# Every engine's work in a new order, in a kernel that runs four graph layers over sixteen graphs

## The edit

All tables of orders are replaced; the pieces and their waits stay. Of the steady tables, of POOL's drain and of SP's steady table the diff is:

```diff
 PE_ORDER = order("""
-    attn.V.4@1 attn.V.5@1 attn.V.6@1 mid.V.7 attn.S.0 attn.S.1 late.agg.0 late.agg.1 mid.turn_ctx.0 late.agg.2
-    attn.S.2 attn.S.3 attn.S.4 late.agg.3 mid.turn_back.0 late.rel.0 attn.S.5 mid.wo.0 late.agg.4 late.agg.5 attn.S.6
-    attn.S.7 attn.S.8 late.rel.1 next.proj.0 late.agg.6 late.agg.7 attn.S.9 attn.S.10 late.rel.2 mid.turn_z.0
-    attn.S.11 late.rel.3 attn.S.12 mid.ff1.0 next.proj.1 attn.S.13 attn.S.14 mid.ff1.1 attn.S.15 mid.ff1.2 mid.ff1.3
-    attn.S.16 attn.S.17 attn.M.0 next.proj.2 mid.ff2.0 mid.ff2.1 mid.ff2.2 mid.ff2.3 attn.T.0 attn.S.18 attn.T.1
-    late.turn_y3.0 attn.S.19 late.near1.0 late.near1.1 attn.S.20 attn.T.2 attn.S.21 late.root.0 late.near_w.0 attn.T.3
-    attn.T.4 attn.T.5 attn.S.22 attn.V.0 attn.T.6 attn.S.23 attn.S.24 late.turn_h1.0 attn.T.7 attn.S.25 late.near2.0
-    attn.T.8 attn.T.9 mid.turn_y1.0 attn.S.26 attn.T.10 attn.S.27 mid.gat_right.0 mid.gat_h.0 attn.S.28 attn.T.11
-    mid.gat_h.1 late.near2.1 late.near2.2 attn.S.29 attn.S.30 late.root.1 attn.T.12 attn.T.13 attn.S.31 late.near_w.1
-    attn.T.14 attn.T.15 attn.M.1 attn.V.1 attn.V.2 mid.gat_turn.0 mid.gat_turn.1 attn.V.3 mid.gat_turn.2
-    mid.gat_turn.3 attn.T.16 attn.T.17 attn.T.18 mid.gat_sum.0 attn.T.19 attn.T.20 attn.T.21 mid.gat_sum.1 attn.T.22
-    attn.T.23 attn.T.24 attn.T.25 mid.gat_sum.2 mid.gat_sum.3 attn.T.26 attn.T.27 attn.T.28 attn.T.29 attn.T.30
-    attn.T.31
+    attn.S.0 attn.S.1 attn.S.2 late.agg.0 late.agg.1 mid.turn_ctx.0 attn.S.3 late.agg.2 late.agg.3 mid.turn_back.0
+    late.rel.0 attn.S.4 attn.S.5 mid.wo.0 late.agg.4 attn.S.6 late.agg.5 attn.S.7 attn.S.8 late.rel.1 late.agg.6
+    attn.S.9 late.agg.7 next.proj.0 attn.S.10 attn.S.11 attn.S.12 late.rel.2 mid.turn_z.0 next.proj.1 late.rel.3
+    attn.S.13 mid.ff1.0 mid.ff1.1 attn.S.14 attn.S.15 mid.ff1.2 mid.ff1.3 attn.S.16 attn.S.17 attn.M.0 next.proj.2
+    mid.ff2.0 mid.ff2.1 mid.ff2.2 mid.ff2.3 attn.T.0 attn.S.18 attn.T.1 late.turn_y3.0 attn.S.19 late.near1.0
+    late.near1.1 attn.S.20 attn.T.2 attn.S.21 late.root.0 late.near_w.0 attn.T.3 attn.T.4 attn.T.5 attn.S.22 attn.V.0
+    attn.T.6 attn.S.23 attn.S.24 late.turn_h1.0 attn.T.7 attn.S.25 late.near2.0 attn.T.8 attn.T.9 mid.turn_y1.0
+    attn.S.26 attn.T.10 attn.S.27 mid.gat_right.0 mid.gat_h.0 attn.S.28 attn.T.11 mid.gat_h.1 late.near2.1 attn.S.29
+    late.near2.2 attn.S.30 attn.T.12 late.root.1 attn.T.13 attn.S.31 late.near_w.1 attn.T.14 attn.T.15 attn.M.1
+    attn.V.1 attn.V.2 mid.gat_turn.0 mid.gat_turn.1 attn.V.3 mid.gat_turn.2 mid.gat_turn.3 attn.T.16 attn.T.17
+    attn.T.18 mid.gat_sum.0 attn.T.19 attn.T.20 mid.gat_sum.1 attn.T.21 mid.gat_sum.2 attn.T.22 attn.T.23 attn.T.24
+    attn.T.25 mid.gat_sum.3 attn.T.26 attn.T.27 attn.T.28 attn.T.29 attn.T.30 attn.T.31 attn.V.4 attn.V.5 attn.V.6
+    mid.V.7@0
 """)
...
 ACT_ORDER = order("""
-    mid.z.0@2 mid.ff1.0@2 next.proj.1@0 mid.ff1.1@2 mid.ff1.2@2 mid.ff1.3@2 attn.M.0@1 late.degree.0@3 late.high.0@3
-    attn.T.0@1 attn.T.1@1 late.y3.0@3 late.near.0@3 next.proj.2@0 attn.T.2@1 attn.T.3@1 attn.T.4@1 attn.T.5@1
-    late.elu.0@3 attn.T.6@1 late.part.0@3 attn.T.7@1 attn.T.8@1 attn.T.9@1 mid.y1.0@2 attn.T.10@1 late.part.1@3
-    late.h1.0@3 mid.h.0@2 mid.leaky.0@2 attn.T.11@1 mid.h.1@2 mid.leaky.1@2 mid.leaky.2@2 mid.leaky.3@2
+    next.proj.0@0 mid.z.0@2 mid.ff1.0@2 mid.ff1.1@2 next.proj.1@0 mid.ff1.2@2 mid.ff1.3@2 late.high.0@3 attn.M.0@1
+    next.proj.2@0 late.degree.0@3 attn.T.0@1 attn.T.1@1 late.y3.0@3 late.near.0@3 attn.T.2@1 attn.T.3@1 attn.T.4@1
+    attn.T.5@1 late.elu.0@3 attn.T.6@1 late.part.0@3 late.h1.0@3 attn.T.7@1 attn.T.8@1 attn.T.9@1 mid.y1.0@2
+    attn.T.10@1 late.part.1@3 mid.h.0@2 mid.leaky.0@2 attn.T.11@1 mid.h.1@2 mid.leaky.1@2 mid.leaky.2@2 mid.leaky.3@2
     mid.gat_top.0@2 late.near.1@3 attn.T.12@1 attn.T.13@1 mid.gat_exp.0@2 mid.gat_exp.1@2 mid.gat_exp.2@2
-    mid.gat_exp.3@2 attn.T.14@1 attn.T.15@1 attn.M.1@1 mid.gat_turn.0@2 mid.gat_turn.1@2 attn.C.0@1 mid.gat_turn.2@2
-    mid.gat_turn.3@2 late.elu.1@3 attn.T.16@1 attn.T.17@1 attn.T.18@1 attn.T.19@1 attn.T.20@1 attn.T.21@1 attn.T.22@1
-    attn.T.23@1 attn.T.24@1 attn.T.25@1 attn.T.26@1 attn.T.27@1 attn.T.28@1 attn.T.29@1 attn.T.30@1 attn.T.31@1
-    mid.high.0@2 mid.C.1 late.agg.0 mid.back.0 late.agg.1 late.agg.2 late.agg.3 next.proj.0
+    mid.gat_exp.3@2 attn.M.1@1 attn.T.14@1 attn.T.15@1 late.elu.1@3 mid.gat_turn.0@2 mid.gat_turn.1@2 attn.C.0@1
+    mid.gat_turn.2@2 mid.gat_turn.3@2 attn.T.16@1 attn.T.17@1 attn.T.18@1 attn.T.19@1 attn.T.20@1 attn.T.21@1
+    attn.T.22@1 attn.T.23@1 attn.T.24@1 attn.T.25@1 attn.T.26@1 attn.T.27@1 attn.T.28@1 attn.T.29@1 attn.T.30@1
+    attn.T.31@1 mid.high.0@2 mid.C.1 late.agg.0 mid.back.0 late.agg.1 late.agg.2 late.agg.3
 """)
...
 DVE_ORDER = order("""
-    attn.S.11@1 late.resid.0@3 attn.S.12@1 attn.S.13@1 attn.S.14@1 attn.S.15@1 next.proj.1@0 late.stats.0@3
-    late.moments.0@3 attn.S.16@1 attn.S.17@1 late.apply.0@3 late.degree.0@3 late.low.0@3 mid.resid.1@2 mid.stats.1@2
-    mid.moments.1@2 attn.S.18@1 attn.S.19@1 mid.apply.1@2 attn.S.20@1 attn.S.21@1 late.root.0@3 late.pre.0@3
-    mid.stats.2@2 attn.S.22@1 late.elu.0@3 mid.moments.2@2 attn.S.23@1 attn.S.24@1 mid.apply.2@2 attn.S.25@1
-    late.part.0@3 attn.S.26@1 attn.S.27@1 late.part.1@3 mid.gat_max.0@2 mid.gat_max.1@2 attn.S.28@1 mid.gat_max.2@2
-    mid.gat_max.3@2 attn.S.29@1 mid.gat_top.0@2 attn.S.30@1 attn.S.31@1 next.barred.0@0 late.rel_mask.0 late.is_one.0
-    late.rel_mask.1 late.root.1@3 late.pre.1@3 late.elu.1@3 next.barred.1@0 late.resid.1@3 mid.gat_inv.0@2
-    attn.no_edge.0@1 late.stats.1@3 mid.resid.3@2 mid.stats.3@2 mid.moments.3@2 mid.apply.3@2 late.moments.1@3
-    mid.low.0@2 next.barred.2@0 attn.S.0 attn.S.1 mid.ctx.0 late.rel_mask.2 attn.S.2 attn.S.3 attn.S.4 late.rel_mask.3
-    late.apply.1@3 attn.S.5 mid.resid.0 mid.stats.0 mid.moments.0 attn.S.6 attn.S.7 mid.apply.0 attn.S.8 attn.S.9
-    next.proj.0 attn.S.10
+    mid.apply.0@2 next.proj.0@0 attn.S.10@1 attn.S.11@1 attn.S.12@1 late.resid.0@3 late.stats.0@3 attn.S.13@1
+    late.moments.0@3 attn.S.14@1 attn.S.15@1 next.proj.1@0 late.apply.0@3 attn.S.16@1 late.low.0@3 attn.S.17@1
+    mid.resid.1@2 mid.stats.1@2 mid.moments.1@2 attn.S.18@1 late.degree.0@3 attn.S.19@1 mid.apply.1@2 attn.S.20@1
+    attn.S.21@1 late.root.0@3 late.pre.0@3 mid.stats.2@2 attn.S.22@1 late.elu.0@3 mid.moments.2@2 attn.S.23@1
+    attn.S.24@1 mid.apply.2@2 attn.S.25@1 late.part.0@3 attn.S.26@1 attn.S.27@1 late.part.1@3 mid.gat_max.0@2
+    mid.gat_max.1@2 mid.gat_max.2@2 attn.S.28@1 mid.gat_max.3@2 attn.S.29@1 mid.gat_top.0@2 attn.S.30@1 late.root.1@3
+    attn.S.31@1 late.pre.1@3 next.barred.0@0 mid.gat_inv.0@2 next.barred.1@0 late.elu.1@3 late.rel_mask.0
+    late.rel_mask.1 late.resid.1@3 late.stats.1@3 late.is_one.0 mid.resid.3@2 mid.stats.3@2 mid.moments.3@2
+    next.barred.2@0 attn.no_edge.0@1 mid.apply.3@2 late.moments.1@3 mid.low.0@2 attn.S.0 attn.S.1 mid.ctx.0
+    late.apply.1@3 attn.S.2 late.rel_mask.2 late.rel_mask.3 attn.S.3 attn.S.4 attn.S.5 mid.resid.0 mid.stats.0
+    attn.S.6 mid.moments.0 attn.S.7 attn.S.8 attn.S.9
 """)
...
 POOL_ORDER = order("""
-    mid.y2.0@3 mid.rstd.0@2 mid.x1.0@2 late.rstd.0@3 mid.rstd.1@2 mid.y1.0@2 mid.rstd.2@2 mid.rstd.3@2 late.rstd.1@3
-    next.adj.0 next.adj.1 mid.x.0
+    next.adj.0 next.adj.1 mid.x.0 mid.y2.0@2 mid.rstd.0 mid.x1.0 late.rstd.0 mid.rstd.1 mid.y1.0 mid.rstd.2 mid.rstd.3
+    late.rstd.1
 """)
...
 POOL_DRAIN = order("""
-    mid.y2.0@12 mid.rstd.0@13 mid.x1.0@13 late.rstd.0@12 mid.rstd.1@13 mid.y1.0@13 mid.rstd.2@13 mid.rstd.3@13
-    late.rstd.1@12 mid.x.0@14 mid.y2.0@13 mid.rstd.0@14 mid.x1.0@14 late.rstd.0@13 mid.rstd.1@14 mid.y1.0@14
-    mid.rstd.2@14 mid.rstd.3@14 mid.y2.0@14 late.rstd.1@13 mid.x.0@15 mid.rstd.0@15 mid.x1.0@15 late.rstd.0@14
-    mid.rstd.1@15 mid.y1.0@15 mid.rstd.2@15 mid.rstd.3@15 late.rstd.1@14 mid.y2.0@15 late.rstd.0@15 late.rstd.1@15
+    mid.x.0@14 mid.y2.0@13 mid.rstd.0@14 mid.x1.0@14 late.rstd.0@13 mid.rstd.1@14 mid.y1.0@14 mid.rstd.2@14
+    late.rstd.1@13 mid.x.0@15 mid.rstd.3@14 mid.y2.0@14 mid.rstd.0@15 mid.x1.0@15 late.rstd.0@14 mid.rstd.1@15
+    mid.y1.0@15 mid.rstd.2@15 mid.rstd.3@15 late.rstd.1@14 mid.y2.0@15 late.rstd.0@15 late.rstd.1@15
 """)
...
 SP_ORDER = order("""
-    next.xT.0 next.bounce.0@0 next.bounce.1@0 attn.x.0@1 attn.M.1@1 next.pack.0@0 late.store.0@3 attn.pack.1 attn.M.0
+    attn.M.0@1 next.bounce.0@0 attn.M.1@1 next.xT.0 next.bounce.1@0 next.pack.0@0 attn.pack.1 late.store.0@3 attn.x.0
 """)
...
```

301 lines of the change are left out of this document (151 added, 150 removed).

## The computation

```
x = layernorm(x + L0(x, adj))   # 8-head attention masked by adj | adj^T | eye, Wo, layernorm, relu FFN 512, layernorm
x = layernorm(x + L1(x, adj))   # graph attention: softmax over j of leaky_relu(h a_l + h a_r) where adj > 0, times h = x W
x = layernorm(x + L2(x, adj))   # sum over 4 relations r of (adj == r) @ x @ W_r, plus a bias
x = layernorm(x + L3(x, adj))   # twice: elu(x W_root + b + (adj == 1)^T x / degree @ W_near)
```

## Where the time went without the edit

| | |
|---|---|
| median of 3 runs | 1299.09 us (1297.57 to 1299.68) |
| the profiled execution | 1296.46 us |
| its span, first to last instruction | 1294.5 us |
| PE busy | 1195.2 us (92%) |
| DVE busy | 968.8 us (75%) |
| ACT busy | 701.0 us (54%) |
| POOL busy | 284.7 us (22%) |
| mean granted clock of PE | 0.970 |

### Its profile

One profiled execution on the slowest core, in us unless ns is written; L12 is line 12 of the kernel. 1 busy time (PEld: TensorE's weight loads), 2 busy tenths in 40 slices (PEclk: granted clock), 3 DMA queues, 4 the chain that ended last, 5 costly groups with the idle time before them and its releaser, 6 DMA issues. The chain is left out here.

```text
span 1294.5 us, 20372 instructions
## 1 busy us (share of the span) xinstructions
PE 1195.2 (92%) x6790; PEld 738.0 (57%) x6790; DVE 968.8 (75%) x3018; ACT 701.0 (54%) x1412; POOL 284.7 (22%) x346
## 2 busy tenths in 40 slices
PE   3999999999999999999999999999999999999764
PEld 1445665656656565665656565565656656666542
DVE  3657496978879686887979788797868788795534
ACT  1245566483736647383754737375573837466422
POOL 3102130403131130313123021312303131222210
PEclk9999999999999999999999999999999999999887
DMA  8640513524251342525144252414325141400000
GB/s 203 146 67 25 99 50 50 107 34 86 58 87 50 58 99 34 98 49 84 50 62 95 34 114 41 76 50 66 90 38 119 34 74 42 82 2 1 9 9 9
DMA packets 42920, 83.38 MB, mean 64 GB/s; under 512 B 7104, under 2 KB 7744, under 8 KB 42688
## 3 DMA queue, kind: packets, MB, share of 16 engines
q1 hardware_dynamic: 38208, 65.31, 24.5%
q0 software_dynamic: 4608, 16.78, 7.7%
HBM read 77.60 MB, written 20.97 MB: 76 GB/s over the span
## 5 line engine op out<-in xcount | busy, mean ns | idle before, releaser
L1047 DVE CUSTOM_DVE_ANT_0 ring<-ring,barred 128x512 f32<-128x512 f32 x512 | 346.2, 705 | 69.2 <-PE ring L662 60.1
L889 ACT ACTIVATE probs<-ring 128x512 f32<-128x512 f32 x512 | 277.9, 597 | 134.1 <-PE ring L680 132.7
L662 PE MATMUL ring<-k_pack,q_pack 65*128 65x512 f32 x512 | 251.5, 540 | 44.1 <-DVE maxima L1047 35.3
L678 PE MATMUL ring<-q_pack,k_pack 66*128 66x512 f32 x512 | 245.1, 524 | 3.8 <-DMA q_pack<-shift 2.5
L680 PE MATMUL ring<-barred,ident 128*128 128x512 bf16 x512 | 204.4, 399 | 0.0
L1255 POOL TENSOR_TENSOR spread_mid<-moments_mid,eps_tile 128x4 f32<-128x4 f32 x64 | 13.5, 211 | 672.2 <-DVE moments_mid L1065 672.2
L662 PEld LDWEIGHTS ring<-k_pack,q_pack 65*128 65x128 f32 x512 | 99.9, 199 | 105.1 <-DVE maxima L1047 54.0
L960 ACT ACTIVATE agg_T<-B_bank 128x512 f32<-128x512 f32 x64 | 38.2, 596 | 192.7 <-PE B_bank L783 192.7
L695 PE MATMUL C_bank<-probs,values 128*32 128x512 f32 x1024 | 123.8, 602 | 0.0
L678 PEld LDWEIGHTS ring<-q_pack,k_pack 66*128 66x128 f32 x512 | 101.2, 198 | 34.2 <-ACT probs L889 13.6
L680 PEld LDWEIGHTS ring<-barred,ident 128*128 128x128 bf16 x512 | 50.5, 99 | 109.2 <-issue 95.2
(11 more groups left out here) (140 smaller groups left out, 2112.7 us busy)
## 6 DMA issues: line engine op xcount, KB each, us to landing
q_pack<-bounce SPq DMA_DIRECT2D x128, 128.0 KB, 3.9
k_pack<-bounce SPq DMA_DIRECT2D x128, 128.0 KB, 5.6
codes<-adj POOLq DMA_DIRECT2D x16, 512.0 KB, 5.3
codesT<-adjT POOLq DMA_DIRECT2D x16, 512.0 KB, 5.2
x_turned<-xT SPq DMA_DIRECT2D x16, 256.0 KB, 3.1
bounce<-q_hi SPq DMA_DIRECT2D x16, 256.0 KB, 3.1
bounce<-q_lo SPq DMA_DIRECT2D x16, 256.0 KB, 3.3
bounce<-k_hi SPq DMA_DIRECT2D x16, 256.0 KB, 3.5
```

The lines of the kernel that those rows point to most:

```text
L662: nc.tensor.matmul(bank_of(g, "S", n)[:, :], q_pack[0:ONE_ROW + 1, h, t * P:(t + 1) * P], k_pack[0:ONE_ROW + 1, h, :], start=True, stop=Tr ...
L678: nc.tensor.matmul(bank_of(g, "T", n)[:, :], k_pack[:, h, kt * P:(kt + 1) * P], q_pack[:, h, :], start=True, stop=False)
L889: nc.scalar.activation(probs[slot % 4][:, j, :], bank_of(g, "T", n)[:, :], ACT.Exp, scale=SCALE).then_inc(exped, 1)
L1047: nc.vector.tensor_tensor_reduce(out=bank, in0=bank, in1=barred[p][:, n % TILES, :], scale=1.0, scalar=-3e38, op0=ALU.add, op1=ALU.max, ac ...
```

## Timing with the edit

New time over old: 0.9608, so faster.

The changed kernel takes 1248.35 us (median of 4 runs, 1241.98 to 1253.63) where the kernel before takes 1299.38 beside it (4 runs); the ratio is 0.9608, 95% interval 0.9552 to 0.9663. 1251 was predicted, with 1239 to 1275 as the range. Its profiled execution took 1244.27 us against 1296.46 before, 52.2 us less.

What follows compares the result with a forecast made beforehand. Bound by PE's waits for DVE's stretched operation: 12 waits (33.1 us) and 11 clock falls (18.7) make 51.8, less 3.6 is 48.2; so 1248.3 for the profiled execution, 1251 for the median, range 1239 to 1275.

Steps and rivals of the forecast that it cites:

- What bounds the kernel: PE waits about 2.76 us at S.8 each graph, as one late.apply.1 operation on DVE waits out POOL's three.
- step 1: On DVE, late.apply.1 ahead of rel_mask.2 and .3 cannot meet POOL's three operations: 1.12 us instead of 5.00.
- Step 2: At S.8 the bank is free about 1 us before PE comes, so the wait and the idle time go.
- Steps 3 and 4: Small new waits behind S.8 and a later gat_turn copy on ACT: 0.3 us per graph, 3.6 in all.
- Step 5: barred.2 and no_edge fit DVE's 1.40 us wait for POOL's rstd; if blocked, some 0.2 us per graph lost.
- Step 6: On SP bounce.1 moves behind attn.M.1, making pack.0 later; costs nothing, with a cover of 2 us or more.
- Rival B: pack.0 comes too late for PE's S.0 of each graph; 1339 us at 8 us of delay; chance 0.05.
- Step 7: Ramp: taken as 0; 8.5 us won if PE's clock rose earlier, 4 lost if later.
- rival C: Ramp or drain win too, most of all by an early rise of the clock: 1239 us; chance 0.08.
- Step 8: Drain: order kept but for neighbours, a delayed apply.3 hidden by PE's T tiles; 0, with 3 us to both sides.
- Rival A: The wait only moves: DVE and ACT keep PE waiting between S.5 and M.0; 1270 us; chance 0.20.
- Rival D: New places of apply.1 do nothing; the stretch comes from its own length or POOL's DMA: 1299 us; chance 0.04.

Runs made afterwards that it cites:

- e1: The kernel before with only late.apply.1 moved on DVE, from behind late.rel_mask.3 to ahead of both masks: 1249.21 us, ratio 0.9631.
- e2: The kernel after with late.apply.1 put back behind late.rel_mask.3 on DVE, ahead of S.3: 1304.76 us, ratio 1.0106.
- e3: The kernel before with POOL's mid.x.0 moved ahead of the adjacency DMAs, leaving one large operation beside late.apply.1: 1249.49 us, ratio 0.9631.
- e7: The kernel before in its old order, with late.apply.1's four tensor_scalar also writing an accumulator: 1244.04 us, ratio 0.9586.
- f1: The kernel after with barred.2 and no_edge moved on DVE ahead of mid.resid.3: 1243.36 us, ratio 0.9577.
- f3: The kernel after with only no_edge moved on DVE ahead of mid.resid.3, barred.2 left behind mid.moments.3: 1242.66 us, ratio 0.9566.
- e8: As e5, and on POOL's drain mid.rstd.3 of graph 14 again ahead of mid.x of graph 15: 1246.33 us, ratio 0.9611.
- e6: The kernel before in its old order, with late.apply.1 as four scalar_tensor_tensor that read two tensors from SBUF: 1298.07 us, ratio 1.0004.
- e5: The kernel after with the first graph's x and its POOL operations ahead of k_pack's second DMA and the adjacency DMAs in the ramp: 1246.91 us, ratio 0.9601.

## Review

### Why the prediction was right, by its own steps

**What bounds the kernel** and **step 1** held: the stretch goes with the place of apply.1 (e1, e2), its length is that of POOL's run (e3), and what stood beside POOL in its place was not stretched.

**Step 2** held: no wait at S.8 in any steady pass, and no fall of the clock. The term for the steady stretch was 11 x 2.76 + 11 x 1.7 = 49.1 us; e7 shows 51.5. It was 2.4 too low, or 0.2 per pass. (The mean of 2.79 and 2.75 is 2.77 and not 2.76, which is 0.1 us over all waits.)

**Steps 3 and 4** were put at 0.3 us per graph. What is left in the kernel after, against e7, is 3.4 us over 12 periods, 0.28 each. The size was right by luck, as the cause was another: no regular wait at S.9, proj.1 or gat_turn shows in the trace, whereas in 8 passes part_lo comes late, in the place of step 5 below, and f1 and f3, which take it away, come within 0.6 us of e7. In e1, where the rest of the order is the old one, 6.75 us are left, in delays of 0.1 to 0.26 us from S.10 to S.11 that the page does not list as waits. The rest of the new order halves that. The range's upper end took 9 us for these two steps, where their own bound of 14 less 3.6 gives 10.4; nothing hangs on it.

**Step 5** failed in part. It asked whether DVE's barred.2 would be blocked by POOL's `rstd` and answered no by a row where `rstd` had begun first. DVE indeed was not. It did not ask the other way round, and POOL's spread_mid was held up by DVE, 1.09 us instead of 0.20 in 8 passes of the steady stretch. The price, 0.35 x 8 = 2.8 us, is close to the 0.2 per graph that the prediction worked out there by the rule from the Trainium skill, SBUF - State Buffer; but it was POOL that waited and not DVE, and most of the 1.09 us is no_edge's, behind the two-input barred.2 (f3). The same page, section Who interferes with whom, says "Issue order, not op shape, decides who blocks"; the trace agrees that both directions occur, with 4.23 us for DVE and 1.09 for POOL.

**Step 6** held with more cover than thought. SP's issues in the kernel after, in one pass:

```profile
622.00 1.45 SPq L601 DMA_DIRECT2D bounce<-k_hi  x1
623.50 0.43 SPq L601 DMA_DIRECT2D bounce<-k_lo  x1
626.06 1.73 SPq L609 DMA_DIRECT2D q_pack<-bounce  x4
627.83 1.83 SPq L609 DMA_DIRECT2D k_pack<-bounce  x4
```

The last is issued by 629.7 and lands 5.6 later, at 635.3; S.0 comes at 639.12, so the cover is 3.8 us where 2 was reckoned. The last bounce DMA was issued at 623.50 and had landed by 626.06, within 2.6 us, not 4.0. Rival B never came near.

**Step 7** took 0 and the profiled pair shows 6.8 us, of which 2.8 are the first of the twelve waits, already in the sum. The other 4.0 are what is left of 7.8 us after a start 3.8 us later. The clock rose at 52 us and not at 71, and the 7.8 are put down to that. The start was not foreseen; the rise is rival C's, but it is no property of the order (f1). **Step 8** took 0 with 3 to both sides; 2.7 was measured, and it goes with the clock (0.88 before, 0.85 after).

**The sum.** 1248.3 was worked out for the profiled execution and 1244.27 measured: 4.0 less. By stretch: steady 48.15 instead of 45.5 (2.7 of it), first wait as predicted, ramp +4.0, drain -2.7. Medians stand at 1248.35 against 1251. The steady term was forecast by its mechanism; that ramp and drain, both put at nothing, moved it by only 1.3 us together is luck. Rival A did not come about: from 400 to 1076 us PE was busy for 674.62 of 676.00 at a clock of 1.00. Rival D is ruled out by e1.

### What to carry to other kernels

When the row of a tile shows a maximum far above its median, lay the other engines' timelines beside the long one before reading any wait behind it: here four operations of 128x128 in the wrong place cost 4.7 us per pass, 2.8 as PE's wait and most of the rest as the clock's fall behind it. Operations of DVE and POOL that hold each other up are to be kept apart in both directions: e8 moved one small piece forward and so set another beside POOL's large operations; when a DVE piece is put into a gap in which DVE waits for POOL, POOL is at work in just that gap, and a gap in which both wait for PE is the better place. Where a new order is to be judged to better than 0.5%, compare one steady stretch of the traces, since the ramp alone differed by 11 us between executions with the same tables.

### What the runs showed of the hardware

- A DVE operation of 0.34 us took 4.23 us beside three POOL operations of 128x512 (before) and 1.80 beside one (e3). It was the third of four that was caught. It began 0.13 us behind POOL's DMA issue, 0.42 us ahead of POOL's first 128x512 operation.
- A DVE operation that began up to 0.1 us behind the start of a POOL operation of 128x512, with a second one behind it, waited for the first alone: 1.29 us for the fourth barred operation in 12 passes of e3, 1.30 us for the first of apply.3 in the drain of e8.
- The same work in the accumulating form took 0.40 us in the same place (e7); with two inputs from SBUF it was stretched (e6). Small POOL operations (128x4) stretched nothing on DVE: four barred operations took 0.62 us beside one of 1.01.
- The other way round, a POOL operation of 128x4 took 1.09 us instead of 0.20 beside barred.2 and no_edge, in some passes of the same order and not in others, and 0.49 us once beside barred.2 alone (f3).
- A wait of PE of 2.8 to 3.0 us had a fall of the granted clock behind it in 11 of 12 passes (12 of 12 in e6), worth some 1.7 us each; a wait of 0.3 us had none (e3).
- With four adjacency DMAs issued by POOL beside the first pack DMAs, PE's wait for k_pack was 3.2 us longer (11.6 against 8.3; 8.8 once they were sent later, in e5, which also sends the first graph's x earlier).
